# Cross-attention and feed-forward layer: projections, norms, turns and output products as jobs between the attention steps, softmax sums added on VectorE, one key tile of 13 in fp32

## The chip, the cores and the metric

One Trainium2 chip, eight cores. Core c takes batch c; every core holds all weights and no core talks to another. The time is device microseconds of the slowest core.

## What is computed

Each core has 256 query rows of width 256 (x) and 1601 context rows of width 128 (ctx), 16 heads of width 128. The reference, cut to what matters:

```python
q = (_layernorm(x) @ Wq).reshape(B, Sq, H, D)      # 256 x 2048
k = (ctx @ Wk).reshape(B, Skv, H, D)               # 1601 x 2048
v = (ctx @ Wv).reshape(B, Skv, H, D)
q, k = rmsnorm(q, gq), rmsnorm(k, gk)
attn = softmax(einsum('bqhd,bkhd->bhqk', q, k) / sqrt(D))
x = x + (attn @ v).reshape(B, Sq, H * D) @ Wo
xn = _layernorm(x)                                 # then a ternary-weight feed-forward
h = layer_norm(gelu(silu(bitlinear158(xn, w1, b1))), ln_g, ln_b)
x = x + bitlinear158(h, w2, b2)
```

## The kernel before

Everything is written by hand: five instruction queues (TensorE, VectorE, ScalarE, GpSimd, and SyncE for the loads), ordered by the code and held together by counting semaphores. A step that comes late therefore holds up whatever stands behind it in its own queue.

The attention works on **units** and **steps**. A unit u (0 to 7) is a pair of heads, 512 query columns wide. A unit has 13 steps t, one for each tile of 128 context rows (the last has 65), so there are 104 steps. Keys and values are never formed for the scores: q is taken through Wk (`qp`, 128x512 for a unit), and the scores of a step are the context tile times qp (`scores`). Every fp32 product is three bf16 products of an upper and a lower part (`product`), so a step's scores are three 512-column matmuls. ScalarE takes the exponential in two halves, scaled row by row with the key norms `rk` (`exponentials`, L446). VectorE forms the lower part p_lo of the probabilities (`p_lower`, L549), and TensorE multiplies them with the context tile (`weighted`, three matmuls of 512 columns into one PSUM bank over 13 steps). TensorE runs the scores three steps ahead (`LAG`), over four PSUM banks.

The softmax sums have two halves: tiles 0 to 6 are added on VectorE (`add_up`, `acc_lower`), tiles 7 to 12 are summed on TensorE by eight one-column matmuls each (`tile_sums`, L1088 and L1089). The weighted context of a unit goes to one of two banks in turn (`BANK_O = (5, 6)`), is split into o_hi (ScalarE) and o_lo (VectorE), and multiplied with the product of Wv and Wo (`through_wvo`); VectorE scales and adds the result into x (`take_out`, L709).

Before the attention lies the whole preparation: 52 projections of context tiles through Wk (`project`, a "k" unit of three 512-column matmuls, only for the key norms), 8 projections of x through Wq (six matmuls each), the squares on ScalarE, halved on GpSimd (`halve`, L338) and reduced on VectorE (`reduce`, L631), the inverse roots (`rsqrt`, 10 or more small chained VectorE operations), eight turns of q (`turn_q`) and eight products with Wk (`through_wk`). The eight products of Wv and Wo (`wv_wo`, fp32, L1048) run in unit 0. The ternary weights of the feed-forward part are made on VectorE in units 1 to 3. The feed-forward part comes last.

## Time and profile before

| what | value |
|---|---|
| median of three runs | 288.61 us (287.85 to 290.71) |
| the profiled execution | 287.58 us |
| its span on the slowest core (core 1) | 285.8 us |
| spans of the other cores | 281.7 to 285.5 us |
| mean granted TensorE clock, core 1 | 0.940 |
| first matmul of the scores | at 76.5 us |
| last matmul of the attention | at 244.8 us |

The profiled execution lies 1.0 us below the median and 1.8 us above its own span. Times in the views are microseconds from the start of the span on core 1. Matmuls are pipelined: a 512-column matmul is recorded as some 0.38 us long, and the next starts about 0.22 us after it. Costs on TensorE are therefore read from start to start; the same holds, more weakly, for ScalarE and VectorE.

### The profile page before, as it was taken

How to read it: one execution, taken by the hardware profiler on the slowest of the kernel's cores; microseconds unless marked ns; L12 is line 12 of the kernel's file. 1: busy time of each engine (PE TensorE's matmuls, PEld its weight loads, DVE VectorE, ACT ScalarE, POOL GpSimd, SP SyncE). 2: the span in 40 equal slices, each digit the busy share in tenths (PEclk: the TensorE clock that was granted, in tenths of full speed). 3: DMA queues.
4: the chain of work that ended last, by engine and by line, in shares of the span. 5: the costliest groups of instructions: out<-in, count | busy, mean ns of one | idle time of the engine just before them, and what ended most of it. 6: DMA issues, size and time to landing. Idle time of an engine off the chain costs nothing.

```text
span 285.8 us, 4742 instructions; the slowest of 8 cores (281.7 to 285.8 us)
## 1 busy us (share of the span) xinstructions
PE 245.4 (86%) x1564; PEld 124.3 (44%) x1564; DVE 237.8 (83%) x489; ACT 179.7 (63%) x432; POOL 57.5 (20%) x75
## 2 busy tenths in 40 slices
PE   4979986996988999999999999999999999753105
PEld 1234433554534654554554544545545545421103
DVE  0987698999999759979999969588597696599996
ACT  2448956996684767767577677586685775226051
POOL 2728469995520000000000000000000000021010
PEclk9979999999899999999999999999999999967557
DMA  6986299700030000000000000000000000000001
GB/s 166 260 253 163 48 322 247 244 5 0 0 149 0 1 2 0 3 0 0 2 1 0 2 3 0 0 2 1 2 0 0 3 0 2 1 0 0 0 0 37
DMA packets 6037, 13.73 MB, mean 48 GB/s; under 512 B 701, under 2 KB 3198, under 8 KB 5374
## 3 DMA queue, kind: packets, MB, share of 16 engines
q1 hardware_dynamic: 6014, 13.44, 16.5%
q8 instruction: 12, 0.20, 0.3%
q14 instruction: 11, 0.09, 0.1%
HBM read 13.17 MB, written 0.26 MB: 47 GB/s over the span
## 4 chain that ended last, share of the span: by engine, by line
PE 57%; DVE 28%; issue 6%; POOL 5%; DMA 2%; ACT 1%; SPq 0%; POOLq 0%; DVEq 0%
PE bank L973 17%; PE bank L975 17%; PE bank L974 16%; POOL sqh L338 4%; DVE n2k L631 2%; DMA p_f<-in_Wk 2%; PE bank L1048 2%; PE bank L1089 2%; DVE qp L549 2%; PE bank L1088 1%; DVE nwt L591 1%; DVE n2k L646 1%; DVE qT_hi L654 1%; PE bank L1133 1%; DVE nwt L590 1%
## 5 line engine op out<-in xcount | busy, mean ns | idle before, releaser
L446 ACT ACTIVATE p_f<-bank,guard,rk 128x256 f32<-128x256 f32 (+1 forms) x208 | 106.0, 563 | 44.3 <-issue 42.5
L549 DVE TENSOR_TENSOR p_lo<-p_f 128x512 bf16<-128x512 f32 (+1 forms) x104 | 71.8, 692 | 23.3 <-ACT p_f L446 22.7
L973 PE MATMUL bank<-p_f,c_hi 128*128 128x512 bf16 (+1 forms) x104 | 40.3, 387 | 0.9 <-DVE p_lo L549 0.9
L975 PE MATMUL bank<-p_f,c_lo 128*128 128x512 bf16 (+1 forms) x104 | 40.2, 386 | 0.0
L338 POOL TENSOR_TENSOR sqh<-sq 128x256 f32<-128x256 f32 x45 | 36.6, 836 | 17.5 <-ACT sq L412 17.4
L975 PE MATMUL bank<-qp,cT_lo 128*128 128x512 bf16 (+1 forms) x104 | 39.3, 378 | 0.0
L974 PE MATMUL bank<-qp,cT_hi 128*128 128x512 bf16 (+1 forms) x104 | 39.3, 378 | 0.0
L973 PE MATMUL bank<-qp,cT_hi 128*128 128x512 bf16 (+1 forms) x104 | 39.3, 378 | 0.0
L974 PE MATMUL bank<-p_lo,c_hi 128*128 128x512 bf16 (+1 forms) x104 | 39.2, 377 | 0.0
L412 ACT ACTIVATE sq<-bank 128x512 f32<-128x512 f32 x45 | 26.2, 616 | 16.7 <-PE bank L988 6.4
L375 POOL TENSOR_TENSOR x_res<-x_res,b_bc 128x256 f32<-128x256 f32 x2 | 1.5, 782 | 172.8 <-DVE f_q L744 172.8
L687 DVE TENSOR_TENSOR acc<-acc,p_f 128x512 f32<-128x512 f32 x40 | 27.3, 683 | 0.0
L973 PE MATMUL bank<-p_f,cT_hi 128*128 128x512 bf16 x48 | 19.8, 413 | 1.9 <-ACT sq L412 1.7
L974 PE MATMUL bank<-wk_lo,cT_hi 128*128 128x512 bf16 x48 | 19.3, 402 | 0.0
L975 PE MATMUL bank<-p_f,cT_lo 128*128 128x512 bf16 x48 | 19.3, 401 | 0.0
L631 DVE TENSOR_REDUCE n2k<-sqh 128x4 f32<-128x256 f32 x39 | 15.2, 412 | 1.7 <-POOL sqh L338 1.4
L418 ACT ACTIVATE sq<-bank 128x128 f32<-128x128 f32 x60 | 16.0, 297 | 0.7 <-PE bank L975 0.3
L1088 PEld LDWEIGHTS bank<-onesb,p_f 128*128 128x128 bf16 (+1 forms) x192 | 13.6, 97 | 6.0 <-DVE p_lo L549 0.8
L975 PEld LDWEIGHTS bank<-p_f,c_lo 128*128 128x128 bf16 (+1 forms) x104 | 9.9, 95 | 13.5
L975 PEld LDWEIGHTS bank<-qp,cT_lo 128*128 128x128 bf16 (+1 forms) x104 | 10.1, 98 | 12.3
L1088 PE MATMUL bank<-onesb,p_f 128*128 128x1 bf16 (+1 forms) x192 | 15.2, 164 | 0.0
L1089 PE MATMUL bank<-onesb,p_lo 128*128 128x1 bf16 (+1 forms) x192 | 15.1, 163 | 0.0
(182 smaller groups left out, 429.4 us busy)
## 6 DMA issues: line engine op xcount, KB each, us to landing
qp<-in_Wq SPq DMA_DIRECT2D x4, 512.0 KB, 12.4
wo_f<-in_Wo SPq DMA_DIRECT2D x1, 2048.0 KB, 15.8
p_f<-in_Wk SPq DMA_DIRECT2D x4, 256.0 KB, 6.4
f_b<-in_WkT SPq DMA_DIRECT2D x1, 1024.0 KB, 14.7
f_a<-in_WvT SPq DMA_DIRECT2D x1, 1024.0 KB, 7.3
wq_lo<-in_w2T SPq DMA_DIRECT2D x1, 1024.0 KB, 17.4
sq<-in_w1T SPq DMA_DIRECT2D x1, 1024.0 KB, 6.0
ctx_f<-in_ctx SPq DMA_DIRECT2D x1, 768.0 KB
```

What stands on the lines that cost most here:

```text
L338: pool.tensor_tensor(o, v[:, :, 0, :], v[:, :, 1, :], ALU.add).then_inc(halved, 1)
L412: act.activation(sq[:, n % 4, :], src, ACT.Square).then_inc(squared, 1)
L418: ins = act.activation(sq[:, n % 4, h], src[:, h], ACT.Square, accum_out=sums[:, j:j + 1])
L446: e = act.activation(p_f[0:rows, t, q], bank[0:rows, s, q], ACT.Exp, scale=rk[0:rows, t, h:h + 1], bias=guard[0:rows, 1:2])
L549: dve.tensor_tensor(dst, src, hi, ALU.subtract).then_inc(made, 1)
L631: dve.tensor_reduce(dst, sqh[:, m % HALF_RING, :].rearrange("p (h d) -> p h d", h=4), AX.X, ALU.add).then_inc(reduced, 1)
L687: dve.tensor_tensor(acc[:, u % 2, :], a, p_f[:, t, :], ALU.add).then_inc(added, 1)
L973: pe.matmul(dst, a_hi, b_hi, start=start, stop=False)
L974: pe.matmul(dst, a_hi, b_lo, start=False, stop=False)
L975: return pe.matmul(dst, a_lo, b_hi, start=False, stop=stop)
L1088: pe.matmul(bank[:, BANK_DEN, c:c + 1], p_hi[0:rows, t, q], onesb[0:rows, :], start=False, stop=False)
L1089: last = pe.matmul(bank[:, BANK_DEN, c:c + 1], p_lo[0:rows, slot, q], onesb[0:rows, :], start=False, stop=(t == NT - 1 and c == 3))
```

## The change

The preparation is cut down to what unit 0 needs, and the rest is spread over the attention as **jobs**. A job (k, q, turn, wk, wvo, den, out, weights) has three parts: TensorE does its product at step n between scores(n+3) and weighted(n); ScalarE and VectorE read the result at their step n+3, behind that step's exponentials and splits. Jobs share three PSUM banks (5, 6, 7) in turn; 24 jobs remain before the first scores (18 k, 2 q, 2 of x, 1 turn, 1 wk).

- The weighted context has one bank (4) instead of two; the denominators come from one "den" job of a unit. All 13 tiles are added on VectorE; `tile_sums` is gone.
- Of each unit, tile 6 is multiplied in fp32 (one matmul), and has no p_lo.
- Squares: most units are summed on ScalarE in four 128-column pieces, 17 of 60 go to VectorE as 512-column reductions. GpSimd halves nothing.
- GpSimd gets the lower parts of Wq and of WkT, the Newton steps of the roots for groups 1 to 3 (12 chained small operations for q, 12 for k), and the ternary weights (12 operations of 128x1024, chained in threes, once the "weights" job of step 87 is through). It starts with none of it until x is normalised. The sums of absolute weights go to ScalarE.

```diff
+    AT = {n: [] for n in range(-LAG, STEPS)}
+    AT[2].append(("turn", 1, 0))
+    AT[5].append(("wk", 1, 0))
+    for g in range(1, G4):
+        B = 2 * g * NT
+        AT[B - 20].append(("q", 0, g))
+        AT[B - 19].append(("q", 1, g))
+        AT[B - 11].append(("turn", 2 * g, 0))
+        AT[B - 8].append(("wk", 2 * g, 0))
+        AT[B - 6].append(("turn", 2 * g + 1, 0))
+        AT[B - 3].append(("wk", 2 * g + 1, 0))
+    for u in range(U):
+        AT[u * NT + (10 if u == 0 else 7)].append(("wvo", u, 0))
+        if u:
+            AT[u * NT + 1].append(("den", u - 1, 0))
+            AT[u * NT + 3].append(("out", u - 1, 0))
+            AT[u * NT + 5].append(("out", u - 1, 1))
+    WEIGHTS_AT = 6 * NT + 9
+    left = k_all[early_k:]
+    for n in range(STEPS):
+        room = 2 if n % NT == 0 else 1 if not AT[n] or AT[n][0][0] == "den" else 0
+        for _ in range(room):
+            if left:
+                t, g = left.pop(0)
+                AT[n].append(("k", t, g))
+    F32_TILES = (6,)
+    O_AT = NT + 2
+    K_SEEDS_BEFORE = 5
...
         @block.gpsimd
+            def newton(y, v, tmp, made):
+                for i in range(3):
+                    link(pool.tensor_tensor(tmp, y, y, ALU.mult))
+                    link(pool.tensor_tensor(tmp, tmp, v, ALU.mult))
+                    link(pool.tensor_scalar(tmp, tmp, -0.5, 1.5, ALU.mult, ALU.add))
+                    last = pool.tensor_tensor(y, y, tmp, ALU.mult)
...
+            pool.wait_ge(xln_made, QT)
+            wq_lower(0)
+            wk_lower(1)
+            wkT_lower(0)
+            normalise_q(0)
+            split_ctx(0, NT // 2)
+            normalise_q(1)
+            split_ctx(NT // 2, NT)
+            for g in range(1, G4):
+                wq_lower(g)
+                if g + 1 < G4:
+                    wk_lower(g + 1)
+                wkT_lower(g)
+                q_roots(g)
+                normalise_q(2 * g)
+                normalise_q(2 * g + 1)
+                k_roots(g)
+            for k in range(4):
+                ternary(k)
...
         @block.vector
-            for u in range(U):
-                for t in range(NT):
+            for n in range(STEPS + LAG):
+                u, t = n // NT, n % NT
+                if n < STEPS:
                     p_lower(u, t)
-                    if 0 < t < SUM_BY_ADD:
+                    if t:
                         add_up(u, t)
+                    if t == NT - 1:
+                        acc_lower(u)
+                if n >= O_AT and (n - O_AT) % NT == 0:
+                    o_lower((n - O_AT) // NT)
+                for _ in AT.get(n - LAG, ()) if n >= LAG else ():
+                    do_job(i)
...
         @block.tensor
+                if t == 0 and u:
+                    pe.wait_ge(o_split, u)
+                dst = bank[:, BANK_O, :]
+                if t in F32_TILES:
+                    pe.wait_ge(expd, n + 1)
+                    last = pe.matmul(dst, ctx_f[0:rows, t, :], p_f[0:rows, t, :], start=start, stop=stop)
...
+            for n in range(STEPS):
+                if n + LAG < STEPS:
+                    scores(n + LAG)
+                for _ in AT[n]:
+                    do_job(i)
+                    i += 1
+                weighted(n)
```

TensorE, at the start of a unit. Before (unit 3), the first product of a unit (`c_hi` with `p_f`) waits for p_split and for the o_split of the unit before the last, which used the same bank:

```order
L973 MATMUL bank<-qp,cT_hi 128x512 [waits expd]
L974 MATMUL bank<-qp,cT_hi 128x512
L975 MATMUL bank<-qp,cT_lo 128x512
L973 MATMUL bank<-p_f,c_hi 128x512 [waits p_split,o_split]
L974 MATMUL bank<-p_lo,c_hi 128x512
```

With the change (unit 5) the row reads the same, but the count waited for is that of the unit just ended:

```order
L1057 MATMUL bank<-p_f,c_hi 128x512 [waits p_split]
L1058 MATMUL bank<-p_lo,c_hi 128x512
L1059 MATMUL bank<-p_f,c_lo 128x512
L1057 MATMUL bank<-qp,cT_hi 128x512 [waits expd]
L1058 MATMUL bank<-qp,cT_hi 128x512
L1059 MATMUL bank<-qp,cT_lo 128x512
L1057 MATMUL bank<-p_f,c_hi 128x512 [waits p_split,o_split]
```

The first three rows are the last step of the old unit; between it and the waiting product stands one step's scores (in units 1 to 3 also two k jobs).

VectorE, at the same place with the change (start of unit 5): the o_lo of the unit just ended stands behind the splits and additions of steps 0, 1 and 2 of the new one.

```order
L657 TENSOR_TENSOR p_lo<-p_f 128x512 [waits pv_done,expd]
L811 TENSOR_TENSOR acc<-p_f 128x512 [waits summed,acc_split,expd]
L657 TENSOR_TENSOR p_lo<-p_f 128x512 [waits pv_done,expd]
L811 TENSOR_TENSOR acc<-acc,p_f 128x512 [waits added,expd]
L657 TENSOR_TENSOR o_lo<-bank,o_hi 128x512 [waits o_hi_made]
```

Its place has moved from step 3 to step 2, and what waits for it from the unit after to the unit itself.

GpSimd, at its end. Before, nothing stands between the second c_lo of unit 0 and the feed-forward part:

```order
L356 TENSOR_TENSOR c_lo<-ctx_f,c_hi 128x896
L375 TENSOR_TENSOR x_res<-x_res,b_bc 128x256 x2
L380 TENSOR_TENSOR f_b<-f_b,lng_bc 128x512 x2
```

With the change, the last Newton step of the key roots (step 73 on) is followed by the ternary weights:

```order
L388 TENSOR_TENSOR rk<-rk,nk 128x52 [waits pool_link]
L419 TENSOR_SCALAR wq_all<-wq_all,w_inv 128x1024 [waits w_inverted]
L420 TENSOR_SCALAR wq_all<-wq_all 128x1024 [waits pool_link]
L421 TENSOR_SCALAR wT<-wq_all 128x1024 [waits pool_link]
L419 TENSOR_SCALAR wq_all<-wq_all,w_inv 128x1024 [waits w_inverted]
```

Three such operations for each of four slices of the weights have moved here from VectorE (L735, L736, L737 before), into the last 14 steps.

## Rows read from the trace of the kernel before

**Rows 1.** Windows: preparation, attention, feed-forward; then an idle stretch and what follows.

```profile
core 1: us, PE busy (x) PEld busy (x) DVE busy (x) ACT busy (x) POOL busy (x), PEclk, DMA share, GB/s
0.00:76.50 76.50, 63.99 (x289) 29.93 (x290) 62.57 (x125) 50.97 (x180) 49.73 (x69) 0.96 0.58 159
76.50:244.90 168.40, 165.80 (x1206) 86.43 (x1203) 139.94 (x249) 115.54 (x231) 3.71 (x3) 1.00 0.02 7
244.90:285.80 40.90, 15.57 (x74) 7.98 (x72) 35.30 (x116) 13.24 (x23) 4.05 (x4) 0.67 0.02 7
68.00:70.40 2.40, 0.05 (x2) 0.01 (x1) 2.37 (x5) 1.16 (x9) 0.99 (x2) 1.00 0.00 0
70.40:74.50 4.10, 4.10 (x17) 2.41 (x18) 3.96 (x12) 1.19 (x2) 0.22 (x1) 0.58 0.00 0
```

**Rows 2.** Timeline of one plain attention step: start, length, engine, line.

```profile
130.92 0.38 PE L975 MATMUL bank<-qp,cT_lo 128*128 128x512 bf16 x1
131.39 1.02 ACT L446 ACTIVATE p_f<-bank,guard,rk 128x256 f32<-128x256 f32 x2 [0.29 <-issue]
...
132.24 0.38 PE L975 MATMUL bank<-qp,cT_lo 128*128 128x512 bf16 x1
132.49 0.68 DVE L549 TENSOR_TENSOR p_lo<-p_f 128x512 bf16<-128x512 f32 x1
133.09 0.68 DVE L687 TENSOR_TENSOR acc<-acc,p_f 128x512 f32<-128x512 f32 x1
```

**Rows 3.** Timeline of TensorE: a turn of q, then two k projections.

```profile
61.02 0.60 PE L1025 MATMUL bank<-ident,p_f 128*128 128x128 f32 x4
61.46 0.39 PE L973 MATMUL bank<-p_f,cT_hi 128*128 128x512 bf16 x1
...
62.13 0.39 PE L973 MATMUL bank<-p_f,cT_hi 128*128 128x512 bf16 x1
```

**Rows 4.** The chain that ended last: one wvo, one sum matmul, one 256-column matmul.

```profile
91.80 0.86 PE bank L1048 x4
...
237.81 0.03 PE bank L1088
...
240.16 0.11 PE bank L973
```

**Rows 5.** Timeline of ScalarE: the first of four squares with sums, then a copy.

```profile
60.57 0.28 ACT L418 ACTIVATE sq<-bank 128x128 f32<-128x128 f32 x1
...
61.59 0.61 ACT L393 ACTIVATE qp<-bank 128x512 bf16<-128x512 f32 x1
```

**Rows 6.** Timeline of GpSimd and VectorE at three places where both read SBUF.

```profile
8.48 3.03 POOL L343 TENSOR_TENSOR wk_lo<-p_f 128x512 bf16<-128x512 f32 x3 [5.94 <-DMA p_f<-in_Wk]
9.58 0.96 DVE L587 TENSOR_SCALAR nwt<-ln_v 128x2 int32<-128x2 int32 x1
...
32.28 0.73 POOL L338 TENSOR_TENSOR sqh<-sq 128x256 f32<-128x256 f32 x1 [0.24 <-ACT sq L412]
32.41 1.82 DVE L549 TENSOR_TENSOR cT_lo<-f_a,cT_hi 128x1152 bf16<-128x1152 f32 x1
33.26 1.56 POOL L338 TENSOR_TENSOR sqh<-sq 128x256 f32<-128x256 f32 x1 [0.24 <-ACT sq L412]
...
76.73 3.48 POOL L356 TENSOR_TENSOR c_lo<-ctx_f,c_hi 128x768 bf16<-128x768 f32 x2
79.31 1.45 DVE L549 TENSOR_TENSOR p_lo<-p_f 128x512 bf16<-128x512 f32 x1
```

**Rows 7.** Groups of GpSimd by form: busy time, mean ns.

```profile
L356 POOL TENSOR_TENSOR c_lo<-ctx_f,c_hi 128x896 bf16<-128x896 f32 x1 | 1.9, 1882 | 0.0
L324 POOL TENSOR_SCALAR_AFFINE_SELECT ident<-ident 128x128 f32<-128x128 f32 x1 | 0.3, 292 | 0.2 <-POOL identb L321 0.2
```

**Rows 8.** Timeline of VectorE in the preparation: two chained steps of a root.

```profile
38.32 0.19 DVE L590 TENSOR_TENSOR nwt<-rq 128x32 f32<-128x32 f32 x1
38.54 0.19 DVE L591 SCALAR_TENSOR_TENSOR nwt<-n2q,nwt 128x32 f32<-128x32 f32 x1
```

More of the change, by code:

```diff
@@ new lines, in xattn_ffn, with bank_at, last_in @@
+    assert not left
+    AFTER = [("den", LAST, 0), ("out", LAST, 0), ("out", LAST, 1)]
+    JOBS = BEFORE + [j for n in range(STEPS) for j in AT[n]] + AFTER
+    SQUARES = [j for j in JOBS if j[0] in "kq"]
+    BY_VECTOR = [j for i, j in enumerate(SQUARES) if j[0] == "k" and (i < early_k + 2 and i % 3 != 2 or i % 6 == 1)]
+    def bank_at(i):
+        return i % 8 if i < len(BEFORE) else JOB_BANKS[i % 3]
+    def last_in(b, i):
+        return max((k for k in range(i) if bank_at(k) == b), default=None)
@@ L114, in xattn_ffn, with square_no, vector_no, head @@
+    def square_no(job):
+        return SQUARES.index(job)
+    def vector_no(job):
+        return BY_VECTOR.index(job)
+    def head(u, c):
+        return 2 * u + c // QT
+    def step_of_split(k):
+        return [n for n in range(STEPS) if n % NT not in F32_TILES][k - 1]
+    F32_TILES = (6,)
+    O_AT = NT + 2
+    K_SEEDS_BEFORE = 5
+    ACC_TILES = NT - 1
     es = ExitStack()
@@ new lines, in weight_means, with do_job @@
+                dve.reciprocal(w_inv[:], w_mean[:]).then_inc(w_inverted, 1)
+            def do_job(i):
+                kind, a, b = JOBS[i]
+                if kind == "k":
+                    if JOBS[i] in BY_VECTOR:
+                        reduce(i)
+                elif kind == "x":
+                    x_lower(i, a)
+                elif kind == "turn":
+                    turn_lower(i, a)
+                elif kind == "wk":
+                    qp_lower(i, a)
+                elif kind == "wvo":
+                    wvo_lower(i, a)
+                elif kind == "den":
+                    reciprocals(i, a)
+                elif kind == "out":
+                    take_out(i, a, b)
+                elif kind == "weights":
+                    weight_means(i)
@@ L952, in _ @@
-            o_lower(LAST)
-            for s in range(2):
-                take_out(LAST, s)
+                if n >= O_AT and (n - O_AT) % NT == 0:
+                    o_lower((n - O_AT) // NT)
+                for _ in AT.get(n - LAG, ()) if n >= LAG else ():
+                    do_job(i)
+                    if JOBS[i][0:2] == ("q", QT - 1):
+                        whole(q_seeds(JOBS[i][2]))
+                    i += 1
+                if n % (2 * NT) == 2 * NT - K_SEEDS_BEFORE and n < STEPS - NT:
+                    whole(k_seeds(n // (2 * NT) + 1))
@@ L955, in _ @@
+            for i in range(i, len(JOBS)):
+                do_job(i)
             whole(both(front_and_scale(0), front_and_scale(1)))
@@ L1002, in project @@
                         pe.wait_ge(wk_lo_made, g)
-                    last = product(bank[:, b, :], cT_hi[:, rows], cT_lo[:, rows], wk_hi[:, cols], wk_lo[:, cols])
+                    last = product(dst, cT_hi[:, rows], cT_lo[:, rows], wk_hi[:, cols], wk_lo[:, cols])
                 else:
@@ new lines, in do_job @@
+            def do_job(i):
+                kind, a, b = JOBS[i]
+                if kind in "kq":
+                    project(i)
+                elif kind == "x":
+                    turn_x(i, a)
+                elif kind == "turn":
+                    turn_q(i, a)
+                elif kind == "wk":
+                    through_wk(i, a)
+                elif kind == "wvo":
+                    wv_wo(i, a)
+                elif kind == "den":
+                    sums(i, a)
+                elif kind == "out":
+                    through_wvo(i, a, b)
+                else:
+                    total_weights(i)
```

836 lines of the change are left out of this document (379 added, 457 removed).

## The prediction

> **What bounds the kernel now.** I read the windows first, then the timeline of one step, then the chain. In the attention stage, 76.5 to 244.9 us, TensorE is busy 165.8 of 168.4 us at full clock, VectorE 139.9, ScalarE 115.5, GpSimd 3.7 [rows 1]. The timeline shows the same from inside: a plain step takes 132.24 - 130.92 = 1.32 us from the last matmul of its scores to that of the next, six 512-column matmuls with no hole between them [rows 2]. So the attention is bound by TensorE. The preparation is not: 76.5 us long, TensorE busy 64.0 by the records; its real work there, by start-to-start prices (52 k at 0.67, 8 q at 1.33, turns and Wk products), is about 53 us, so some 23 us are idle. The feed-forward part (40.9 us, TensorE busy 15.6) is a chain on VectorE and ScalarE that the change leaves alone. A gain can only come from TensorE work taken away, or from idle time in the preparation. A loss comes from every wait put on TensorE in the attention.
>
> **TensorE work from the first scores on, after the change.** 104 steps at 1.31 make 136.2 us. A k projection costs 62.13 - 61.46 = 0.67, a turn 61.46 - 61.02 = 0.44 [rows 3]; a wvo 0.86, a 256-column matmul 0.11, a one-column sum 0.03 [rows 4]. Jobs: 34 k, 22.8; 6 q (two k each), 8.0; 7 turns, 3.1; 7 Wk products of six 256-column matmuls, 4.6; 8 wvo, 6.9; 14 output products of six, 9.1; 7 den of eight sums, 1.5. The fp32 tile replaces three bf16 passes (0.65) by one fp32 product: a wvo does two of 256 columns in 0.86, so 512 columns cost 0.86, 0.21 more, 8 times, 1.7. Sum 193.9 us. The old stage of 168.4 held 8 x 48 sums of tiles 7 to 12, 8 x 8 of acc; with them goes 448 x 0.027 = 12, and 1.7 + 1.7 come back. So the work shrinks by 8.6 us overall.
>
> **Preparation.** GpSimd now does nothing until x is normalised. Before, it worked beside it, and a chained VectorE operation on two columns took 0.96 us [rows 6], where a chained one without company takes 0.22 from start to start (38.54 - 38.32) [rows 8]. The twelve of them finish the normalised x at about 12.1, some 4 us earlier than now. From there the chain is on VectorE and ScalarE: cT_lo part 2 until 16.9 (the k units of tiles 4 to 8 need it), five k and two q at partly low clock until 24.0, squares of q until 25.7 (four with sums and a copy take 61.59 - 60.57 = 1.0, plus 0.5) [rows 5], roots of q 2.4, two reductions 1.2, roots of k 2.8, a reduction and the lower part of the turned q 1.3, c_hi and a reduction 2.0, lower part of qp 0.7: 36.2 us for the first scores, against 76.5. If the small operations stretch again as in [rows 6], or the loads come late, 42; if reductions of 512 cost no more than now, 34. VectorE, not TensorE, sets this stretch: TensorE has 16 us of work in it.
>
> **The bank of the weighted context.** This is the wait that the change adds. weighted(13u) waits for o_lo of the unit just ended, and o_lo stands on VectorE behind the addition of step 13u+2. Its scores are issued just before weighted(13u-1). By the timeline, counted from the last scores matmul (130.92): exponentials start at +0.47 and end at +1.49, the split starts at +1.57, the addition at +2.17 [rows 2], o_lo would start at +2.77, take 0.68, and release TensorE at +3.55. TensorE, which has only weighted(13u-1) and scores(13u+3) to do, is there at +0.22 + 1.31 = +1.53. It stands 2.0 us, at the four boundaries into units 4 to 7. Into units 1 to 3 a k job at step 13u-1 and two at 13u fill it but for 0.1. Sum 8.4 us. What is queued behind on TensorE: everything, first the scores of 13u+4. It can't be below zero, and not above 2.5 each unless something else holds VectorE.
>
> Does such a hole cost clock? In 68.0 to 70.4 TensorE was idle, and in the 4.1 us behind it the granted clock is 0.58, between the 1.2 and 2.4 GHz levels [rows 1]: 4.1 x 0.42 = 1.7 us lost. The attention stage, whose longest hole on TensorE was 1.2 us, keeps 1.00 throughout. 2.0 lies between the two, nearer to 2.4; I count 1.7 at two of the four, 3.4 us, with bounds 0 and 6.8.
>
> **GpSimd beside VectorE.** Three places show what happens when both read SBUF with two operands: sqh, started at 33.26 under cT_lo (32.41 to 34.23), took 1.56 instead of 0.73; p_lo, started at 79.31, took 1.45 instead of 0.68, until c_lo had ended at 80.21; and the 0.96 above ended with a wk_lo boundary [rows 6]. One stands until the other's instruction is over. The Trainium skill states this (SBUF — State Buffer, Who interferes with whom): the port pair that VectorE and GpSimd share is a lock held for the whole instruction, taken by a VectorE instruction with two SBUF inputs against a GpSimd one that reads SBUF. The trace agrees, with 1.45 for 0.68.
>
> The ternary weights fall into the last 14 steps, 12 operations of 1024 columns with one input. No row shows one. Two-input operations of 512 read as many elements: 3.03 / 3 = 1.0 us [rows 6]; that of 896 took 1.88 [rows 7], so 2.1 bounds it. At one such operation a step, VectorE needs 1.2 (split and addition, 0.60 each) + 1.0 in a step in which TensorE needs 1.5: 12 x (1.0 - 0.3) = 8.4, less the 1.7 us by which VectorE runs ahead: 6.7 us. With 2.1 and both VectorE operations of a step held: 12 x 2.7 - 6 x 1.5 - 1.7 = 21.7. If VectorE always gets in first: 0. I take 6.7, from the nearest row. The Trainium skill (GPSIMD Engine Reference, Elementwise — side-by-side cycle accounting) puts the best one-input loop at about 1.8 cycles an element at 1.2 GHz; as an estimate by that page an operation takes 1.5 us, this term is 12.7, and the kernel comes out at 301; no row here shows it. On VectorE the ternary work cost TensorE nothing, since VectorE had 28 us to spare.
>
> Key roots: seeds at steps 21, 47, 73, needed by the exponentials of 26, 52, 78, which leaves 7.4, 6.7 and 5.2 us. A small GpSimd operation is between 0.1 and 0.73; a 128x128 one took 0.29 [rows 7]. With 0.05 for the link and 0.2 for being held by VectorE, 12 take 6.4: 1.2 late in the last group, taken as 1.5 in all, bounds 0 and 9. Lower parts of Wq and Wk in the attention: 1 us, bounds 0 and 4. Start of the first step 0.5.
>
> ScalarE stays under: a k step costs it at most 1.02 + 1.0 [rows 2, 5] against 1.98 on TensorE, other steps less. VectorE alone also: per unit 24 splits and additions at 0.60, acc_lo, o_lo and wvo_lo 1.8, take_out 1.7, 18 us against 19.6. The fp32 tile takes 8 x 0.6 from it, which had not been on the path.
>
> **Sum.** 36.2 + 193.9 + 0.5 + 8.4 + 3.4 + 6.7 + 1.5 + 1.0 = 251.6 for the end of the attention, against 244.9. The tail, 40.9, plus 0.3 because o_lo of the last unit is no longer split in two: 292.8 of span, 294.6 with the 1.8 around it, for an execution that is 1.0 under the median: 295.5 beside 288.6. I say 295 us. The gain of 8.6 in work and 5 of idle preparation is spent on 8.4 + 3.4 of bank waits and 9 of sharing.
>
> **Rivals.**
> 1. *Sharing and clock cost nothing* (VectorE always in front, small GpSimd operations at 0.1): 295.5 - 3.4 - 6.7 - 1.5 - 1.0 = 283 us. For it: GpSimd has 20 us of attention and 9 us behind it before the ternary weights are wanted, and VectorE has gaps. Against: p_lo was made to wait in the one place where it met c_lo. This is the faster side; it decides at a ternary price under 0.5 us.
> 2. *Partly*: only the bank wait and half of the sharing: 288 to 290, no measurable change.
> 3. *Sharing in full*: the 21.7 above, or clock lost at all four holes and late roots: 305 to 312.
> 4. *Preparation not shortened*: if the 41 jobs and roots ahead of unit 0 chain worse (first scores at 42), 301.
>
> **Chances.** Forecast case (291.5 to 300) 0.37, rival 1 0.30, rival 2 0.18, rivals 3 and 4 0.15. A measurement of this kernel can tell about 1% from no change. Faster by over 1% (under 285.7): 0.30; within 1%: 0.20; slower: 0.50. The range takes rival 1 with a little better preparation (280) and the lower part of rival 3 (307). The slower cases alone run from 291.5 to 307.
>
> **What the profile after would show.** First scores at 36 (34 to 42). Four idle stretches of about 2 us of TensorE ahead of the c_hi product of units 4 to 7, released by o_lo, and none into units 1 to 3. The granted clock below 1 behind some. Twelve GpSimd operations of 1024 columns from about step 90, and p_lo or acc of 1.5 us and more beside them, with TensorE waiting for p_lo. Last attention matmul at 252. The forecast is wrong if p_lo keeps its 0.68 there, or if the roots of units 2, 4 and 6 hold the exponentials for more than 3 us.

## The result and the profile after

The changed kernel takes 303.9 us (median of four runs, 302.7 to 305.1) against 288.6: ratio 1.052, 95% interval 1.045 to 1.058. Slower was right, and 303.9 lies inside the range; but the change is 15.3 us where 6.4 were forecast. Nine microseconds are to be found. In a few executions of some kernels below, the cores of a die ran at a lower clock than the others whatever the kernel did; medians and ratios leave these executions out.

The profiled execution took 304.0, its span is 302.2 on core 0. Windows of core 0 (us from the span's start, length, busy times, then the granted clock, DMA share and GB/s), the same three stages as [rows 1] and then what follows the starts of units 4 and 7:

```profile
core 0: us, PE busy (x) PEld busy (x) DVE busy (x) ACT busy (x) POOL busy (x), PEclk, DMA share, GB/s
0.00:40.30 40.30, 26.22 (x85) 10.03 (x87) 22.27 (x67) 20.48 (x84) 9.29 (x18) 0.83 0.90 231
40.30:260.40 220.10, 200.52 (x979) 98.33 (x997) 182.69 (x292) 164.27 (x537) 72.75 (x100) 0.96 0.05 19
260.40:302.20 41.80, 14.91 (x80) 8.35 (x80) 35.84 (x117) 13.25 (x23) 4.05 (x4) 0.71 0.02 6
160.60:166.00 5.40, 5.17 (x20) 2.07 (x22) 2.54 (x5) 1.02 (x2) 0.00 (x0) 0.50 0.01 3
240.20:244.70 4.50, 4.46 (x18) 1.68 (x20) 2.97 (x3) 1.02 (x2) 4.25 (x5) 0.50 0.00 0
```

Against the forecast (first scores at 36.2, end of the attention 251.6, span 292.8), the preparation is 4.1 us longer, the attention 220.1 instead of 215.4, so 4.7, and the tail 41.8 instead of 41.2: 9.4 in all, on core 0, the slowest. (Its first scores are also the latest: on the other seven cores they come at 37.2 to 39.0.) The clock, 1.00 in the attention before [rows 1], is 0.96, and it is 0.50, the 1.2 GHz level, behind the two idle stretches that end at 160.6 and 240.2.

What TensorE waited for from 38 to 262 us, by the waits (total, times, longest):

```profile
PE bank L1057 <- DVE o_lo L657: 17.0, 6, 4.5
PE bank L1057 <- DVE p_lo L657: 1.1, 3, 0.4
```

By the timeline the stretches that end with o_lo are 0.3 us ahead of unit 1, 1.5 ahead of unit 2, then 4.0, 2.6, 4.2 and 4.5 ahead of units 4 to 7. Four places, as forecast; but 2.0 was forecast for each. The next four fences show why they are longer. Ahead of unit 4 (timeline of GpSimd, VectorE, ScalarE and the first product of the unit on TensorE):

```profile
152.01 2.34 POOL L373 TENSOR_TENSOR wq_lo<-wq_all 128x1024 bf16<-128x1024 f32 x1
152.53 2.37 DVE L811 TENSOR_TENSOR acc<-acc,p_f 65x512 f32<-65x512 f32 x1
154.32 1.48 POOL L378 TENSOR_TENSOR wkT_lo<-wkT_f 128x512 bf16<-128x512 f32 x1
154.93 1.41 DVE L657 TENSOR_TENSOR acc_lo<-acc 128x512 bf16<-128x512 f32 x1
156.26 0.59 ACT L463 ACTIVATE o_hi<-bank 128x512 bf16<-128x512 f32 x1
...
159.88 0.68 DVE L657 TENSOR_TENSOR o_lo<-bank,o_hi 128x512 bf16<-128x512 f32 x1
160.61 0.61 PE L1057 MATMUL bank<-p_f,c_hi 128*128 128x512 bf16 x1 [3.99 <-DVE o_lo L657]
```

GpSimd's key roots have just ended, its lower part of Wq starts at once, and the last addition of the unit, 0.68 us by itself, takes 2.37 beside it, acc_lo 1.41. o_hi is there at 156.85; o_lo, a queue of late splits and additions further down, starts 3.0 us after it. Ahead of unit 5 it is GpSimd's scaling of the next q, two operations in 2.92 us, beside which an addition takes 1.53:

```profile
185.61 2.92 POOL L408 TENSOR_TENSOR qf<-qf,rq 128x512 f32<-128x512 f32 x2
...
186.10 1.53 DVE L811 TENSOR_TENSOR acc<-acc,p_f 128x512 f32<-128x512 f32 x1
...
188.29 0.40 PE L1057 MATMUL bank<-p_f,c_hi 128*128 128x512 bf16 x1 [2.57 <-DVE o_lo L657]
```

The prediction has no term for this operation in the attention, and no run takes it out alone. Ahead of unit 6:

```profile
207.37 0.70 POOL L388 TENSOR_TENSOR rk<-rk,nk 128x52 f32<-128x52 f32 x1
208.11 1.02 ACT L547 ACTIVATE p_f<-bank,guard,rk 128x256 f32<-128x256 f32 x2 [2.67 <-POOL rk L388]
...
210.40 1.08 ACT L566 ACTIVATE f_q<-wq_all 128x1024 bf16<-128x1024 f32 x1
...
212.33 0.63 ACT L463 ACTIVATE o_hi<-bank 128x512 bf16<-128x512 f32 x1
...
213.72 0.68 DVE L657 TENSOR_TENSOR o_lo<-bank,o_hi 128x512 bf16<-128x512 f32 x1
...
214.46 0.61 PE L1057 MATMUL bank<-p_f,c_hi 128*128 128x512 bf16 x1 [4.16 <-DVE o_lo L657]
```

Here ScalarE is late: the unit's first exponential waits 2.67 us for the last Newton step, and the sums of absolute weights stand in ScalarE's row ahead of o_hi. Ahead of unit 7 it is the ternary weights:

```profile
235.39 0.59 ACT L463 ACTIVATE o_hi<-bank 128x512 bf16<-128x512 f32 x1
...
236.25 1.35 POOL L420 TENSOR_SCALAR wq_all<-wq_all 128x1024 f32<-128x1024 f32 x1
236.62 1.52 DVE L657 TENSOR_TENSOR p_lo<-p_f 128x512 bf16<-128x512 f32 x1
...
239.50 0.68 DVE L657 TENSOR_TENSOR o_lo<-bank,o_hi 128x512 bf16<-128x512 f32 x1
...
240.24 0.61 PE L1057 MATMUL bank<-p_f,c_hi 128*128 128x512 bf16 x1 [4.48 <-DVE o_lo L657]
```

This ternary operation takes 1.35 us, and the split and the two additions queued beside such operations 1.52 each instead of the 0.68 of [rows 2]. o_lo is 3.5 us behind o_hi.

The preparation (timeline of VectorE and TensorE):

```profile
8.54 0.69 DVE L657 TENSOR_TENSOR wk_lo<-wk_f 128x512 bf16<-128x512 f32 x1 [7.41 <-DMA wk_f<-in_Wk]
...
28.28 0.17 DVE L744 TENSOR_SCALAR n2q<-n2q 128x8 f32<-128x8 f32 x1 [3.87 <-ACT squares_out L493]
...
36.01 0.74 DVE L779 SCALAR_TENSOR_TENSOR qT_lo<-bank,g_cols,qT_hi 128x512 bf16<-128x512 f32 x1
36.81 0.40 PE L1057 MATMUL bank<-qT_hi,wkT_f 128*128 128x256 bf16 x1 [2.15 <-DVE qT_lo L779]
...
40.31 0.38 PE L1057 MATMUL bank<-qp,cT_hi 128*128 128x512 bf16 x1
```

From the first wk on, 31.8 us pass to the first scores. In the kernel before, VectorE started on wk at 6.8 on core 1, from whose times the forecast was made; with it, 29.4 were forecast (36.2 - 6.8). Here it started at 8.54; over the eight cores at 5.4 to 8.5.

### The profile page after: what moved, and what is told of

Read it like the earlier page. It is cut to its first block, busy times and chain, and to the rows that moved or that the text cites. A ratio compares the mean times of both kernels' runs of the same rounds, so it can differ in the third digit from the quotient of the medians.

```text
span 302.2 us, 4135 instructions; the slowest of 8 cores (298.9 to 302.2 us)
## 1 busy us (share of the span) xinstructions
PE 241.6 (80%) x1142; PEld 116.7 (39%) x1164; DVE 240.8 (80%) x474; ACT 198.0 (66%) x644; POOL 86.1 (28%) x121
## 4 chain that ended last, share of the span: by engine, by line
PE 53%; DVE 28%; issue 8%; ACT 6%; DMA 2%; POOL 2%; DVEq 0%; SPq 0%; ACTq 0%
PE bank L1057 16%; PE bank L1059 15%; PE bank L1058 15%; DVE acc L811 7%; DVE p_lo L657 3%; DMA wk_f<-in_Wk 2%; ACT p_f L547 2%; ACT squares_out L493 2%; PE bank L1140 2%; PE bank L1212 2%; DVE o_lo L657 1%; PE bank L1072 1%; DVE acc_lo L657 1%; DVE p_f L942 1%; DVE f_h L697 1%
## 5 line engine op out<-in xcount | busy, mean ns | idle before, releaser
L657 DVE TENSOR_TENSOR p_lo<-p_f 128x512 bf16<-128x512 f32 x96 | 72.7, 759 | 34.0 <-ACT p_f L547 33.6
L811 DVE TENSOR_TENSOR acc<-acc,p_f 128x512 f32<-128x512 f32 (+1 forms) x88 | 69.1, 785 | 0.4
L1057 PE MATMUL bank<-p_f,c_hi 128*128 128x512 bf16 (+1 forms) x91 | 36.6, 402 | 18.1 <-DVE o_lo L657 17.0
L493 ACT ACTIVATE squares_out<-bank 128x128 bf16<-128x128 f32 x172 | 46.2, 320 | 1.4 <-PE bank L1059 1.4
L493 ACT ACTIVATION_READ_ACCUMULATOR squares_out<-bank 128x1 f32 x172 | 40.6, 253 | 0.0
L1057 PE MATMUL bank<-wk_f,cT_hi 128*128 128x512 bf16 x47 | 19.9, 424 | 3.6 <-DVE cT_lo L657 3.3
L1057 PEld LDWEIGHTS bank<-p_f,c_hi 128*128 128x128 bf16 x96 | 9.5, 99 | 29.3 <-DVE o_lo L657 20.2
L1059 PE MATMUL bank<-wk_f,cT_lo 128*128 128x512 bf16 x48 | 20.1, 418 | 0.1
L486 ACT ACTIVATE sq<-bank 128x512 f32<-128x512 f32 x17 | 10.3, 622 | 12.1 <-PE bank L1072 7.9
L1058 PEld LDWEIGHTS bank<-qp,cT_hi 128*128 128x128 bf16 (+1 forms) x104 | 10.3, 99 | 15.7 <-issue 4.1
L1057 PEld LDWEIGHTS bank<-qp,cT_hi 128*128 128x128 bf16 (+1 forms) x104 | 10.4, 100 | 14.2 <-issue 3.5
L834 DVE SCALAR_TENSOR_TENSOR x_res<-bank,rec,x_res 128x256 f32<-128x256 f32 x32 | 13.9, 475 | 1.9 <-PE bank L1059 1.9
```

Of the source, the lines that this page charges most:

```text
L486: act.activation(sq[:, m % SQ_RING, :], src, ACT.Square).then_inc(squared, 1)
L493: ins = act.activation(squares_out[:, n % 2, h], src[:, h], ACT.Square, accum_out=sums[:, j:j + 1])
L657: dve.tensor_tensor(dst, src, hi, ALU.subtract).then_inc(made, 1)
L811: dve.tensor_tensor(acc[0:rows, u % 2, :], a, p_f[0:rows, t, :], ALU.add).then_inc(added, 1)
L834: ins = dve.scalar_tensor_tensor(out=x_res[:, c % QT, :], in0=bank[:, bank_at(i), j * DIM:(j + 1) * DIM], scalar=rec[:, u % 2, c:c + 1], i ...
L1057: pe.matmul(dst, a_hi, b_hi, start=start, stop=False)
```

## The experiments

All were compared with the kernel before in runs on the same chip. Beside the ratio, two lengths are read in each profiled execution: the **preparation** (from VectorE's start on the first wk to the first scores) and the **stretch** (from the first scores to the last product of the weighted context), each as the median over the eight cores. They leave the first load and the tail out. Between the cores of one execution the stretch differs by 1.6 us at most, with no_fp32_tile (2.8) as the exception, and the preparation by 0.6 to 3.6 us.

| kernel | median us | ratio to before, interval | preparation | stretch |
|---|---|---|---|---|
| after | 303.9 | 1.052 (1.045 to 1.058) | 31.7 | 219.9 |
| roots_early | 295.7 | 1.023 (1.020 to 1.027) | 31.4 | 212.1 |
| no_ternary | 298.8 | 1.035 (1.030 to 1.039) | 30.8 | 215.9 |
| o_lo_ahead | 294.2 | 1.020 (1.017 to 1.024) | 31.6 | 212.2 |
| fill_holes | 299.4 | 1.036 (1.031 to 1.040) | 31.6 | 215.8 |
| two_banks | 294.3 | 1.021 (1.017 to 1.024) | 31.8 | 210.2 |
| ternary_vector | 304.4 | 1.054 (1.047 to 1.060) | 31.3 | 220.9 |
| no_fp32_tile | 302.3 | 1.047 (1.042 to 1.052) | 31.1 | 218.0 |
| prep_order | 308.7 | 1.070 (1.067 to 1.074) | 34.8 | 222.0 |
| prep_roots | 305.4 | 1.056 (1.050 to 1.061) | 29.5 | 223.1 |
| prep_c_lo | 302.5 | 1.048 (1.040 to 1.055) | 30.4 | 220.0 |
| one_bank_early | 296.4 | 1.027 (1.022 to 1.032) | 34.4 | 208.6 |
| two_banks_early | 294.6 | 1.022 (1.018 to 1.026) | 34.9 | 208.0 |
| one_bank_best | 290.1 | 1.004 (1.001 to 1.007) | 29.5 | 206.8 |
| two_banks_best | 288.5 | 0.999 (0.996 to 1.002) | 30.5 | 206.2 |
| two_banks_gpsimd | 287.9 | 0.997 (0.995 to 0.999) | 30.4 | 205.5 |
| two_banks_no_fp32 | 287.3 | 0.994 (0.991 to 0.998) | 30.4 | 204.5 |
| two_banks_c_lo | 286.2 | 0.990 (0.987 to 0.994) | 30.2 | 203.3 |

### Late roots: roots_early

```diff
-    K_SEEDS_BEFORE = 5
+    K_SEEDS_BEFORE = 9
```

> One number: the seeds of the key roots stand at step 17, 43 and 69 instead of 21, 47 and 73. Theory 1 (the stretches in which TensorE stands for o_lo are long because GpSimd delivers the key roots late, 2.7 and 3.0 us of idle ScalarE, and everything on ScalarE and VectorE is shifted by it): the exponentials of steps 26, 52 and 78 wait for nothing, the stretch into unit 2 goes from 1.5 to under 0.5 us, into unit 4 from 4.0 to about 2.3, into unit 6 from 4.2 to about 3; with one loss of clock less, about 299 us. Theory 2 (the stretch is the length of its own chain exponential, o_hi, o_lo): the stretches stay at 4 us, 303.9 us.

Measured 295.7, 8 us less; the stretch lost 7.8. Ahead of units 2, 4, 5, 6 and 7 TensorE now stands for 0, 1.7, 2.6, 2.4 and 4.5 us. Unit 6's start in this kernel:

```profile
204.22 0.60 ACT L463 ACTIVATE o_hi<-bank 128x512 bf16<-128x512 f32 x1
...
205.58 0.68 DVE L657 TENSOR_TENSOR o_lo<-bank,o_hi 128x512 bf16<-128x512 f32 x1
...
206.32 0.40 PE L1057 MATMUL bank<-p_f,c_hi 128*128 128x512 bf16 x1 [2.36 <-DVE o_lo L657]
```

Theory 1 holds, and more than it said: the early roots also move GpSimd's lower parts away from the unit's end. The 7.8 us hold more than lateness: waits for o_lo fall from 17.0 to 11.2 us, and the rest is mostly clock, since behind the wait into unit 4, now 1.7 us, the granted clock stays at 1.00. One number took back half of the loss.

### The ternary operations: no_ternary and ternary_vector

```diff
             def ternary(k):
-                link(pool.tensor_scalar(w, w, w_inv[:, k // 2:k // 2 + 1], ROUND, ALU.mult, ALU.add))
-                link(pool.tensor_scalar(w, w, ROUND + 1.0, ROUND - 1.0, ALU.min, ALU.max))
-                pool.tensor_scalar(wT[:, k * F:(k + 1) * F], w, 1.0, -ROUND, ALU.mult, ALU.add).then_inc(w_ternary, 1)
+                pool.memset(wT[:, k * F:(k + 1) * F], 1.0).then_inc(w_ternary, 1)
```

> GpSimd's twelve operations that make the ternary weights are left out; four memsets stand in their place, so the feed-forward part multiplies with ones. Theory 1 (the ternary operations cost only by making VectorE late at the start of unit 7): the stretch into unit 7 goes from 4.5 to about 2.0 us, the granted clock behind it stays 1, nothing else moves: 303.9 - 2.5 - 2.2 = 299 us. Theory 2 (they slow every one of the last 14 steps, as the prediction had it with 6.7 us): 296 us or less. If sharing costs nothing: 304 us.

Measured 298.8, the stretch 4.0 less. The wait into unit 7 is 1.96 us:

```profile
233.62 0.59 ACT L461 ACTIVATE o_hi<-bank 128x512 bf16<-128x512 f32 x1
...
235.21 0.68 DVE L655 TENSOR_TENSOR o_lo<-bank,o_hi 128x512 bf16<-128x512 f32 x1
...
235.95 0.43 PE L1055 MATMUL bank<-p_f,c_hi 128*128 128x512 bf16 x1 [1.96 <-DVE o_lo L655]
```

This is the bank's chain by itself, with VectorE on time: the 2.0 us of the prediction. Theory 1 holds for the place and the time; that the clock stays at 1 behind it did not come true (see below). Then the same operations on VectorE, one behind each step:

```diff
-            for k in range(4):
-                ternary(k)
...
+    TERNARY_AT = range(91, 103)
...
+                if n in TERNARY_AT:
+                    next(weights)      # one of the same twelve operations, on VectorE
```

> The twelve ternary operations go back to VectorE, one behind each step from 91 to 102; GpSimd has none. Nothing is left out. Theory 1 (a GpSimd operation costs VectorE more than it would cost on VectorE itself: 1.35 us each there, p_lo and acc beside it 1.5 instead of 0.68 us, against 0.6 us for the same operation on VectorE in the kernel before): the stretch into unit 7 goes to 2.0 us, waits for p_lo in unit 7 rise to 4 or 5 us, since VectorE then needs 1.8 us in a step of 1.3; 301 us. Theory 2 (GpSimd does take work off VectorE): slower than 304 us. As no_ternary showed 298.8, the ternary work is worth 5 us on GpSimd.

Measured 304.4, the stretch 1.0 longer than after. The wait into unit 7 fell only to 3.2 us, and waits for p_lo rose:

```profile
PE bank L1069 <- DVE o_lo L656: 15.8, 6, 4.2
PE bank L1069 <- DVE p_lo L656: 2.5, 3, 1.3
```

Theory 1 falls here: with one bank and one operation a step, VectorE does this work no cheaper than it is held by GpSimd doing it. The Trainium skill (Perfetto Trace Analysis, Optimizing Scalar/DVE Operations) says that moving operations between these two engines might not help, since they share an SBUF port; this pair of runs agrees, with 0.5 us between them.

### o_lo's place: o_lo_ahead

```diff
+    O_LO_AT = NT + 1
...
+                if n >= O_LO_AT and (n - O_LO_AT) % NT == 0:
+                    o_lower((n - O_LO_AT) // NT)
                 if n < STEPS:
                     p_lower(u, t)
                     if t:
                         add_up(u, t)
-                if n >= O_AT and (n - O_AT) % NT == 0:
-                    o_lower((n - O_AT) // NT)
```

> On VectorE alone, o_lo stands ahead of the split of step 13u+1 instead of behind the addition of step 13u+2. Theory 1 (o_hi is ready and o_lo stands behind VectorE's backlog of p_lo and acc): o_lo starts when o_hi ends, the stretches go from 4.0, 2.6, 4.2, 4.5 us to about 1.6, 1.6, 3.6, 1.9: 6.6 us less, and one or two losses of clock go: 294 to 297 us. Theory 2 (VectorE is late as a whole, so the same wait comes back at the next p_lo): waits for p_lo rise by as much, 302 to 304 us.

Measured 294.2, with two_banks the best of the single edits. The waits:

```profile
PE bank L1058 <- DVE o_lo L658: 7.8, 5, 3.7
PE bank L1058 <- DVE p_lo L658: 5.4, 10, 1.0
```

9.2 us of waits for o_lo are gone and 4.3 come back as waits for p_lo, nearly all in unit 7, where the ternary operations now show at every second step. The stretches ahead of units 4 to 7 are 1.6, 1.0, 3.7 and 1.0: only ScalarE's lateness into unit 6 is left, and only behind it does the clock still fall. The waits fell by 4.9 us and the stretch by 7.7; most of the difference is the clock. Both theories have a part, theory 1 the larger.

### The clock: fill_holes

```diff
+    FILL = {4: 16, 5: 8, 6: 16, 7: 16}
...
+            def fill(n, i):
+                u, t = n // NT, n % NT
+                if t == 0 and u in FILL:
+                    dst = bank_free(i)
+                    for _ in range(FILL[u]):
+                        pe.matmul(dst, identb[:], cT_hi[:, 0:W], start=True, stop=True)
...
+                fill(n, i)
                 weighted(n)
```

> Ahead of the first product of units 4, 6 and 7 TensorE gets 16 products of constants of 512 columns (3.5 us), of unit 5 eight (1.7 us), into a free bank; they fill most of the idle stretches and make them no longer. Theory 1 (the low clock behind the stretches costs 6.5 us of the 15 by which the kernel is slower): the granted clock stays 1 from the first scores to the end of the attention, 297 to 299 us. Theory 2 (the low clock costs nothing, since VectorE sets the pace there): 304 us.

Measured 299.4, the stretch 4.1 less. The window of the whole stretch on core 0 (columns as in the first windows), and unit 6's start:

```profile
40.50:256.10 215.60, 206.83 (x1033) 102.01 (x1053) 183.34 (x291) 163.95 (x537) 73.04 (x100) 1.00 0.05 18
```

```profile
207.80 3.40 PE L1205 MATMUL bank<-cT_hi,identb 128*128 128x512 bf16 x15
211.90 0.40 PE L1058 MATMUL bank<-p_f,c_hi 128*128 128x512 bf16 x1 [0.70 <-DVE o_lo L658]
```

The added matmuls do nothing useful, the stretches without useful work are as long as before (3.4 + 0.7 us for the 4.2 ahead of unit 6), and the kernel is 4.5 us faster because the clock stays at 2.4 GHz. Theory 1 holds; 4.1 us is the net price, since TensorE at full speed meets VectorE sooner and waits for p_lo go from 1.1 to 2.5.

### The second bank: two_banks

```diff
-    S_RING = 4
+    S_RING = 3
...
-    BANK_O, JOB_BANKS = 4, (5, 6, 7)
+    BANKS_O, JOB_BANKS = (3, 4), (5, 6, 7)
...
-                if t == 0 and u:
-                    pe.wait_ge(o_split, u)
-                dst = bank[:, BANK_O, :]
+                if t == 0 and u >= 2:
+                    pe.wait_ge(o_split, u - 1)
+                dst = bank[:, BANKS_O[u % 2], :]
```

> The weighted context gets two banks in turn as before the change; the bank comes from the scores, which run two steps ahead over three banks instead of three over four. Theory 1 (the single bank is what turns VectorE's lateness into idle TensorE): the 17 us of waits for o_lo and the 4.3 us of low clock behind them go; GpSimd's sharing comes up as waits for p_lo, 5 to 8 us, most in the last unit. From the first scores to the last weighted product 202 to 205 us instead of 219.9, 286 to 289 us in all. Theory 2 (VectorE, busy 80% of the span, sets the pace of the whole attention): waits for p_lo all over, 212 us or more for that stretch, 296 us or more.

Measured 294.3, stretch 210.2: between the two theories.

```profile
PE bank L1057 <- DVE p_lo L657: 10.7, 11, 2.4
...
PE bank L1057 <- DVE o_lo L657: 1.1, 2, 0.6
```

Of 17.0 us of waits for o_lo 1.1 are left, but 10.7 are now waits for p_lo, the longest (2.4, 1.8 and 1.8) at the starts of units 4, 6 and 7, where o_lo was waited for. So waits as a whole fell by 6.3 us of 18.1, and most of the other gain is clock, which fell behind one stretch instead of three. The single bank is not the only root of these waits: VectorE's and ScalarE's lateness holds TensorE there with two banks also. This kernel differs in one more thing, the scores' lead of two steps instead of three; no run tells its part in the waits for p_lo.

### The fp32 tile: no_fp32_tile

```diff
-    F32_TILES = (6,)
+    F32_TILES = ()
```

> All 13 tiles as three bf16 products again, in the changed kernel. Theory 1 (as predicted: the fp32 tile costs TensorE 0.21 us a unit and its relief of VectorE is worth nothing): 302 us. Theory 2 (VectorE's lateness makes the stretches ahead of units 4 to 7, so 0.6 us more of VectorE a unit makes them longer): 305 to 308 us.

Measured 302.3. The stretch is 217.1 or 217.2 on four cores, 218.8 on one and 219.7 to 219.9 on three, median 218.0, where after has 219.3 to 220.3. So theory 1 holds roughly (1.6 us in the whole time, with intervals that overlap); theory 2 falls. What parts the cores is the clock. Behind the same 2.57 us wait into unit 5, the granted clock of the next 4 us is 0.60 on core 0 (stretch 219.7) and 1.00 on core 2 (217.1); the core with 218.8 ran longer at the low clock behind unit 6. Part of the gain in the median is therefore the clock's, and the tile's own price is not known from this run to better than about 1 us.

### The preparation: prep_order, prep_roots, prep_c_lo

prep_order makes c_hi ahead of the roots of q and the roots of k behind the lower part of the turned q:

```diff
                 elif JOBS[i] == ("q", QT - 1, 0):
+                    dve.wait_ge(ld["ctx"], 32)
+                    dve.tensor_copy(c_hi[:], ctx_f[:]).then_inc(c_hi_made, 1)
                     whole(q_scales(0))
-                elif JOBS[i] == ("k", NT - 1, 0):
-                    whole(k_scales(0))
                 elif JOBS[i] == ("turn", 0, 0):
-                    dve.wait_ge(ld["ctx"], 32)
-                    dve.tensor_copy(c_hi[:], ctx_f[:]).then_inc(c_hi_made, 1)
+                    whole(k_scales(0))
```

> Ahead of the first scores VectorE does the same work in another order: c_hi ahead of the roots of q, where VectorE stands idle for 3.9 us, and the roots of k (3 us) behind the lower part of the turned q instead of ahead of it. Theory 1 (the preparation is longer than forecast because the small operations and c_hi stand in one row on VectorE between the squares and the first scores): first scores 31.6 us behind the first landing of wk become 29, the kernel 301 us. Theory 2 (TensorE's low clock and the late loads set it): 31.6 us stays, 304 us.

It failed, 308.7: the preparation grew to 34.8. GpSimd and VectorE in its trace:

```profile
33.31 1.88 POOL L412 TENSOR_TENSOR c_lo<-ctx_f,c_hi 128x896 bf16<-128x896 f32 x1
```

```profile
33.12 0.27 DVE L752 TENSOR_SCALAR n2k<-n2k 128x52 f32<-128x52 f32 x1
33.43 1.80 DVE L685 TENSOR_SCALAR nk<-n2k 128x52 int32<-128x52 int32 x1
35.27 1.82 DVE L686 TENSOR_SCALAR rk<-nk 128x52 int32<-128x52 int32 x1
```

The early c_hi let GpSimd's c_lo and its lower parts start beside the roots of k, and steps that take 0.19 in the changed kernel took 1.8. The stretch is 2.1 longer too: the granted clock of the first 5 us behind the first scores was 0.50 on core 0, where the changed kernel has 1.00. I had walked into the effect that I was studying. prep_roots keeps GpSimd away by making c_hi last:

```diff
-                elif JOBS[i] == ("k", NT - 1, 0):
-                    whole(k_scales(0))
                 elif JOBS[i] == ("turn", 0, 0):
+                    whole(k_scales(0))
+                elif JOBS[i] == ("wk", 0, 0):
                     dve.wait_ge(ld["ctx"], 32)
                     dve.tensor_copy(c_hi[:], ctx_f[:]).then_inc(c_hi_made, 1)
```

> Ahead of the first scores VectorE makes the lower part of the turned q ahead of the roots of k, and c_hi only behind the lower part of qp, so that GpSimd's c_lo can't run beside the roots as it did in the last try (0.21 us operations took 1.8). Theory 1 (VectorE's order sets the start of the scores): the first scores come 29 us behind the first landing of wk instead of 31.6, 301 us. Theory 2 (the work on VectorE is the same in sum, so only the order of two waits changes): 304 us.

The preparation came to 29.5, as theory 1 said, and the stretch grew by 3.2: the first steps wait for c_lo and for the p_lo beside it. 305.4, so the gain was given back with interest. prep_c_lo is prep_order with GpSimd in another order, c_lo in VectorE's idle time:

```diff
-            normalise_q(0)
             split_ctx(0, NT // 2)
-            normalise_q(1)
             split_ctx(NT // 2, NT)
+            normalise_q(0)
+            normalise_q(1)
+            pool.wait_ge(qp_lo_made, 1)
```

> VectorE makes c_hi in its idle time ahead of the roots of q, GpSimd makes c_lo right behind it, ahead of the scaling of q, and starts no lower part before the first qp is done; the roots of k stand behind the lower part of the turned q. Theory 1 (both VectorE's order and GpSimd's company set the start): no small operation above 0.3 us, first scores 29 us behind the first landing of wk, the first step waits for nothing but one p_lo: 300 us. Theory 2 (the time comes back in the first steps, as VectorE stays behind by the same work): 304 us.

Preparation 30.4, stretch unchanged, 302.5: 1.4 us less, between the theories, and the intervals of this kernel and of the changed one overlap.

### Together

one_bank_early and two_banks_early join K_SEEDS_BEFORE = 9 and prep_order's edit with o_lo_ahead's or two_banks'.

> Early seeds of the key roots, o_lo ahead and the other order of the preparation together, one bank. If the causes are separate: 8 (roots) and about 5 of the 9.7 (o_lo; part of it was the late roots' doing) and 2.5 off 303.9 give 288 us. The ternary operations stay as waits for p_lo in the last unit, 5 to 6 us. If they are one cause seen three times: 293 us.

> Two banks, early seeds and the other order of the preparation together. The whole of the waits for o_lo is gone and the roots hold nothing: 199 to 203 us from the first scores to the last weighted product, 281 to 285 us in all, faster than the kernel before. If the scores' shorter lead (two steps) makes every late exponential a wait: 290 us.

They took 296.4 and 294.6 us, far above what was expected. Both carry prep_order's fault: 3 us of preparation, and 2.1 of stretch (222.0 against 219.9). Measured from prep_order's stretch, the early roots and o_lo's place give 222.0 - 208.6 = 13.4 us together, where alone they gave 7.8 and 7.7, so they overlap by about 2. With two banks the early roots give some 4: 210.2 + 2.1 = 212.3 would be two_banks with that fault, and 208.0 was measured.

```diff
+    K_SEEDS_BEFORE = 9
-    WEIGHTS_AT = 6 * NT + 9
+    WEIGHTS_AT = 6 * NT - 3
+    TERNARY_AT = range(79, 103, 2)      # on VectorE; two_banks_gpsimd leaves them on GpSimd
```

This, prep_roots' order and two banks are two_banks_best; with o_lo_ahead instead of the second bank it is one_bank_best; two_banks_c_lo has prep_c_lo's order; two_banks_no_fp32 has F32_TILES = () as well.

> Two banks, early seeds of the roots, the order of prep_roots, the weights job at step 75 instead of 87 and the ternary operations on VectorE at every second step from 79. If VectorE's load with GpSimd's sharing is the last bound: waits for p_lo fall from 13 to about 6 us, from the first scores to the last weighted product 203 us instead of 210, and 286 to 288 us with the shorter preparation. If VectorE is simply full: 209 us and 292.

> The same with one bank and o_lo ahead: four stretches of 1.0 to 1.6 us stay, too short to cost clock: 204 to 206 us for the stretch, 287 to 290 us.

> two_banks_best with the preparation of prep_c_lo instead of its own, which stood 2.2 us for c_lo and 2.0 for p_lo at the first steps: 284 to 286 us, 1% faster than the kernel before. If the preparation's order brings nothing: 287 to 289.

> two_banks_c_lo without the fp32 tile. If VectorE has room once nothing holds it: 1.7 us faster than two_banks_c_lo. If VectorE is the bound: 2 to 5 us slower.

> two_banks_c_lo with the ternary operations left on GpSimd, behind the early weights job (step 78 on). In the changed kernel VectorE did them no better than GpSimd (304.4 against 303.9). If GpSimd's are as cheap here, 286 to 287 us, no difference from two_banks_c_lo; if what they hold of VectorE (12 times 0.8 us) comes all in one unit and can't be caught up, waits for p_lo in unit 6 rise by 2 to 3 us and the kernel takes 288 to 290.

two_banks_best, one_bank_best and two_banks_c_lo each came out at most 0.5 us above the range of their first theory. With the roots early and the ternary operations spread, one bank with o_lo ahead has a stretch of 206.8 us and two banks one of 206.2: once its chain is on time, the single bank costs little.

two_banks_c_lo takes 286.2 us against 289.1 for the kernel before in the same comparison, ratio 0.990 (0.987 to 0.994): the fastest version. The intervals of two_banks_no_fp32 and two_banks_gpsimd also lie below 1, by less. The window of its stretch (core 0, columns as in the first windows) and its waits:

```profile
39.30:242.70 203.40, 196.47 (x998) 96.08 (x998) 179.76 (x303) 163.64 (x536) 52.81 (x86) 1.00 0.06 19
```

```profile
PE bank L1069 <- DVE p_lo L657: 5.3, 9, 1.0
```

The clock is 1.00, and TensorE is busy 196.5 of 203.4 us. With the ternary operations on GpSimd the stretch is 2.2 us longer and the whole time 287.9, just under the 288 to 290 of the second case. Here they are cheaper on VectorE after all; but on VectorE they are spread over 24 steps and on GpSimd they follow each other, and no run parts the engine from the spacing. Without the fp32 tile the stretch is 1.1 us longer instead of 1.7 shorter: here the 0.6 us that the tile saves VectorE a unit are worth more than the 0.2 that it costs TensorE.

## Why the prediction came out as it did

**What bounds the kernel.** Right for the kernel before. For the changed one "VectorE alone also" stays under TensorE (18 us a unit against 19.6) left out what GpSimd holds of it: VectorE is busy 182.7 of 220.1 us in the attention, and with no bank to wait for, TensorE waited 10.7 us for p_lo.

**TensorE's work, 193.9.** By subtraction: 220.1, less the 18.2 of idle stretches (0.25 us and more) up to the last weighted product and the 6.3 that low clock took (half of 5.2, 3.0 and 4.5 busy us behind the starts of units 4, 6 and 7), leaves 195.6. Off by 1.7. The fp32 tile at 1.7 us agrees with no_fp32_tile (1.6, part of it clock); in two_banks_c_lo the tile is a gain.

**Preparation, 36.2.** This step failed, by 4.1 us on core 0 and by 1.0 to 2.8 on the others. The first load was 1.7 late (8.54 for 6.8), but most of that did not stay: forecast and measured ends are 16.9 and 17.7 for cT_lo, 25.7 and 28.3 for the squares of q, 33.4 and 36.7 for the lower part of the turned q, 36.2 and 40.3 for the first scores. So 0.8 us were lost by the end of cT_lo, and 3.3 in the chain behind it: in the projections at low clock (about 1 us) and the squares behind them, in gaps of 0.24 us where VectorE waits for an engine, and in the two k projections that TensorE, at low clock again, still had to do at the end. That VectorE's order sets a part of this stretch is shown by prep_roots (29.5 for 31.7). The roots and the reductions took what the sum said.

**The bank wait, 8.4.** The mechanism, the four places and the size of the chain by itself were right: 1.96 us with VectorE on time. The bound "not above 2.5 each unless something else holds VectorE" was met by its own exception at each boundary: 4.0, 2.6, 4.2, 4.5. The step that failed here is that the other terms were added beside this wait, when they lengthen it.

**Sharing, 6.7 + 1.5 + 1.0.** The sum was near, the parts were not. Of the twelve ternary operations eight took 1.35 or 1.36 us and the four that also read w_inv 1.12 to 2.06, 1.47 on average, between the bounds of 1.0 and 2.1; p_lo and acc beside them up to 1.52. Yet without them the stretch was 4.0 us shorter, not 6.7; that a part of their delay lay under the wait for the bank is my reading, and no run shows it apart. The price that failed is that of the late roots and the lower parts: 2.5 together in the sum, 7.8 by roots_early, with the wait for the bank and the clock that they lengthen. I had looked at how late an exponential would be, and not at what stands behind it: a late exponential or a held addition in the last steps of a unit lengthens the one wait of the attention that nothing hides. The estimate of 1.5 us an operation from the Trainium skill (GPSIMD Engine Reference, Elementwise — side-by-side cycle accounting) was nearer to the measured 1.47 than my 1.0; the term of 12.7 worked out with it was not near the 4.0.

**Clock, 3.4.** This term failed by size: it was lost behind three stretches, not two, twice for longer than the 4.1 us of [rows 1]: 6.3 us by the windows, 4.1 net by fill_holes.

**Tail.** 41.8 for 41.2.

So of the 9.4 us of span, 4.1 are preparation, 2.9 clock, 1.7 work and its small gaps, 0.6 the tail, and 0.1 the waits. That the waits came out at 18.2 for 18.1 is luck: a wrong split met a right total. The direction, which the forecast gave 0.50, was right and so was the mechanism of the bank; the terms mis-sized were the preparation (36.2, measured 40.3), the clock (3.4, measured 6.3) and, hidden in the right total, the late roots and lower parts. (Against the median the miss is 8.9, as the profiled execution lay at the median and not 1.0 under it.) Rival 4, which asked for first scores at 42 and gave 301, and rival 3, with low clock at all holes and late roots, were both partly the case. Rival 1 fell: by subtraction (18.2 - 8.4 + 6.3) sharing and clock cost some 16 us. What stays open is how far the 1 us of the preparation at low clock is VectorE's doing, what the scaling of q ahead of unit 5 costs by itself, and what the shorter lead of the scores costs with two banks.

## What to carry to other kernels

Where one wait cannot be hidden (the single buffer at a unit's end), price everything that makes its chain late at that place: here one number that moved a dozen small GpSimd operations four steps ahead was worth 8 us, and moving one VectorE instruction ahead of four others 9.7, each with the clock that the shorter waits saved; the two overlap. Work given to GpSimd beside a busy VectorE is not free, and must be counted in VectorE's time as the difference between its instruction alone and beside the other. When an edit starts something earlier, look at what it now runs beside.
